# A mixture-of-experts loop: VectorE's residual of the next tile's rows moves behind the product of this tile

## The chip, the cores and the metric

One NeuronCore of a Trainium2 chip runs the whole kernel. The metric is device microseconds of one execution, the median of three runs. The profile is one more execution, taken by the hardware profiler.

## The reference

The input `x` is 2 x 2048 tokens of 256 features (4096 tokens). Two layers follow each other. The first adds to x a state-space scan and a sign-weighted linear layer, both of a layer norm of x. The second adds a causal attention with position slopes, and a block of its own: rms norm, rotary attention, rms norm, then a mixture of 8 experts of which each token uses two:

```
logits = h @ gate_w.T;  topw, topi = top_k(softmax(logits), 2);  topw /= sum(topw)
for e in range(8):
    g = silu(h @ w13[e, :512].T) * (h @ w13[e, 512:].T)
    out += (g @ w2[e].T) * wfull[:, e:e+1]
return x + out
```

Only the last part, the loop over the experts, is touched here. All is float32.

## The kernel before

The program runs in stages: `front`, `middle`, `attention`, `after` (projections, routing and the scatter of each token's row to a place sorted by expert, in the DRAM tensor `expert_rows`), and `experts` (from L1857). Each engine has a program of its own, written out by hand; the order of instructions in it is the order in the source, and engines meet only in semaphores.

`experts` works through NTILES = 72 tiles of 128 sorted rows. The steps of tile n, by engine:

- SyncE: `load(n)` (L1912 to L1916) brings the rows into `x_in` (two buffers, n % 2). It waits until `turn_rows(n - 2)` and `tags(n - 2)` are done with that buffer. `store(n)` (L1919 to L1921) writes the result `y` back to `expert_rows`. In the loop the order is load(k+4), store(k), load(k+5), store(k+1), and so on. Each of the two reads the row number from a table into a register between its wait and its DMA.
- TensorE: `turn_rows(n)` (L1976) transposes the rows into the one bank `ps_h`; `up(n)` (L1989) multiplies them with w13 of the tile's expert, in three parts (high x high, high x low, low x high), into `ps_g` and `ps_u`; `turn_products(n)` (L2000) transposes g; `down(n)` (L2008) multiplies with w2 into the one bank `ps_y`. Its loop is, for each n: up(n), turn_rows(n+1), turn_products(n-1), down(n-2).
- ScalarE: `rows(n)` (L2048) copies `ps_h` rounded into `hT[0]`; `silu(n-1)` (L2054); `products(n-2)` (L2059) copies the turned g out of PSUM.
- VectorE: `low_rows(n)` (L2088) writes what the rounding left, `ps_h - hT[0]`, into `hT[1]`; it waits for `rows(n)`. `tags(n)` (L2095, L2096) keeps the token numbers and weights of tile n out of `x_in`. `product(n)` (L2101) is silu times `ps_u`. `result(n)` (L2108) takes `ps_y` times the weight into `y`; it waits for `down(n)`.
- GpSimd: the low parts of w13 for experts 2 to 7 (L1943), and then for each n an indirect DMA (L1950) that adds `y` of tile n to the output rows. It waits for `result(n)` and for the addition before to land, and with that it lets `tags` go on four buffers later (`s_ok`).

The waits that matter are these:

```
turn_rows(n):  pe.wait_ge(s_hT, n + AHEAD)        # low_rows(n - 1) done, ps_h free
up(n):         pe.wait_ge(s_hT, n + (1 + AHEAD))  # low_rows(n) done
down(n):       pe.wait_ge(s_y, n + AHEAD)         # result(n - 1) done, ps_y free
load(n):       sp.wait_ge(s_ht, n + 1);  sp.wait_ge(s_tag, n + 1)
```

AHEAD is 2, and each of these semaphores begins at 2. In the VectorE loop, tags(n), low_rows(n+1), product(n) and result(n-2) follow each other.

Of the kernel before, what the change touches and what calls it, by code (L numbers as in the profile page):

```python
# [1450 lines left out]
NTILES = TOK * 2 // TR + NE  # L1451
# [405 lines left out]
def experts(nc, A, M, out):  # L1857
# [5 lines left out]
    with ExitStack() as ctx:  # L1863
# [39 lines left out]
        @block.sync  # L1903
        def _(sp):
            for r in range(R):
                sp.sem_inc(s_st[r], 16)
            sp.sem_inc(s_tag, AHEAD)

            def rows_of(n):
                return sp.value_load(M["tile_rows"][0:1, ds(n, 1)], min_val=0, max_val=HSROWS // TR - 1)  # L1910

            def load(n, s):  # L1912

                sp.wait_ge(s_ht, n + 1)
                sp.wait_ge(s_tag, n + 1)
                sp.dma_start(x_in[s][:, :], hs_d[:, ds(rows_of(n), 1), :].rearrange("p o d -> p (o d)")  # L1916
                             ).then_inc(s_x[s], 16)

            def store(n, r):  # L1919
                sp.wait_ge(s_y, n + (1 + AHEAD))  # L1920
                sp.dma_start(hs_d[:, ds(rows_of(n), 1), 0:D].rearrange("p o d -> p (o d)"), y[r][:, :]  # L1921
                             ).then_inc(s_st[r], 16)

            for n in range(4):
                load(n, n % 2)
            with sp.Fori(0, NTILES // 4 - 1) as i:
                for r in range(R):
                    load(i * 4 + (r + 4), r % 2)
                    store(i * 4 + r, r)
            for n in range(NTILES - 4, NTILES):  # L1930
                store(n, n % R)
            sp.wait_ge(s_first, SUMMED)
            sp.wait_ge(s_add, NTILES * 16)
            sp.dma_start(out[0:P, :], sum0[:, :]).then_inc(s_first, 16)
            sp.wait_ge(s_first, STORED)
# [140 lines left out]
        @block.vector  # L2076
        def _(dve):
            v = nc.vector
            dve.sem_inc(s_up, AHEAD)
            dve.sem_inc(s_g, AHEAD)  # L2080
            dve.sem_inc(s_y, AHEAD)
            dve.sem_inc(s_hT, AHEAD)

            def low_rows(n, s):

                dve.wait_ge(s_hi, n + 1)
                high = hT[0][s][:, :, :].rearrange("p k t -> p (k t)").bitcast(F32)
                v.tensor_tensor(hT[1][s][:, :, :].rearrange("p k t -> p (k t)"), ps_h[:, 0:D], high,  # L2088
                                ALU.subtract).then_inc(s_hT, 1)

            def tags(i, n, s, r):

                dve.wait_ge(s_x[s], i * 16 + 16)
                dve.wait_ge(s_ok, n + 1)
                v.tensor_copy(token[r][:, :], x_in[s][:, D:D + 1])  # L2095
                v.tensor_copy(weight[r][:, :], x_in[s][:, D + 1:D + 2]).then_inc(s_tag, 1)  # L2096

            def product(n, s):
                dve.wait_ge(s_si, n + 1)
                dve.wait_ge(s_gt, n + 1)  # L2100
                v.tensor_tensor(g[s][:, :], si[s][:, :], ps_u[s][:, :], ALU.mult).then_inc(s_g, 1)  # L2101

            def result(i, n, r):
                dve.wait_ge(s_dn, n + (1 + AHEAD))

                dve.wait_ge(s_st[r], i * 16 + 16)
                dve.wait_ge(s_ok, n + 1)
                v.tensor_scalar(y[r][:, :], ps_y[:, 0:D], weight[r][:, :], None, ALU.mult).then_inc(s_y, 1)  # L2108

            for i in range(OWN_LOW * KD):  # L2110
                dve.wait_ge(s_raw[i // KD], RAW[i // KD])
                v.tensor_tensor(low[:, i, :], low[:, i, :].bitcast(F32), w13[:, i, :].bitcast(F32),
                                ALU.subtract).then_inc(s_low, 1)
            low_rows(0, 0)
            for n in range(2):
                tags(0, n, n, n)
                low_rows(n + 1, 1 - n)
                product(n, n)
            with dve.Fori(0, NTILES // R - 1) as i:
                for o in range(R):  # L2120
                    n = i * R + (o + 2)
                    tags(i * 2 + (o + 2) // 2, n, o % 2, (o + 2) % R)
                    low_rows(n + 1, 1 - o % 2)
                    product(n, o % 2)
                    result(i, i * R + o, o)
            i = NTILES // R - 1
            for o in range(2):
                n = NTILES - 2 + o
                tags(n // 2, n, o, (o + 2) % R)
                if n + 1 < NTILES:  # L2130
                    low_rows(n + 1, 1 - o)
                product(n, o)
                result(i, n - 2, o)
            for o in range(2, R):
                result(i, i * R + o, o)
            dve.wait_ge(s_last, 32)
            v.tensor_tensor(sum0[:, :], last[0][:, 0:D], M["res0"][:, :], ALU.add).then_inc(s_first, 1)  # L2137
            dve.wait_ge(s_first, 1)
            v.tensor_tensor(sum0[:, :], sum0[:, :], last[1][:, 0:D], ALU.add).then_inc(s_first, 1)  # L2139
# [131 lines left out]
```

## Time and profile before

| | |
|---|---|
| median of 3 runs | 2615.59 us (2615.48 to 2619.51) |
| profiled execution, its own time | 2615.48 us |
| its span, first to last instruction | 2613.6 us |
| TensorE busy | 2339.5 us (90%) |
| VectorE busy | 1918.1 us (73%) |
| ScalarE busy | 1515.9 us (58%) |
| GpSimd busy | 577.7 us (22%) |
| mean granted TensorE clock | 0.950 of full |

The span is cut by stages: the experts' loop begins about 2200 us after the start and takes the last 410 us. 1.9 us of the execution's time lie outside the span. Times in rows are microseconds from the span's start; SPq and POOLq are the parts of SyncE and GpSimd that issue DMAs and handle semaphores.

### The profile page before, as it was taken

The page shows a single profiled execution, that of the slowest core. Times are in us where ns is not written, and L with a number is a line of the kernel's source. Part 1 is how long each engine was busy: PE and PEld are TensorE (multiplying, and loading weights), DVE is VectorE, ACT ScalarE, POOL GpSimd, SP SyncE. Part 2 cuts the span into 40 slices and gives each one's busy share as a digit, 9 for nine tenths or more (in the row PEclk, how much of TensorE's full clock was granted, in tenths as well). Part 3 has the DMA queues.
Part 4 walks back from the last instruction along what each step waited for, and adds up shares of the span by engine and source line. Part 5 has one row for each costly group of instructions (what it writes and reads, how often), then busy time and mean ns, then how long its engine had stood idle before and what let it go on. Part 6 is the DMA issues. An engine that isn't in the chain of part 4 may idle for free. (4 is left out here: it accounts for less than half of the span.)

```text
span 2613.6 us, 52877 instructions
## 1 busy us (share of the span) xinstructions
PE 2339.5 (90%) x18274; PEld 1272.9 (49%) x18275; DVE 1918.1 (73%) x4030; ACT 1515.9 (58%) x3290; POOL 577.7 (22%) x836
## 2 busy tenths in 40 slices
PE   3299986999999999999999999999997882899997
PEld 2155542444444444444444444444442652788886
DVE  6767666899999999999999999999991563233332
ACT  2033321787787787787787787777776551222221
POOL 4412100111111111111111111111000265523323
PEclk9599995899999999999999999999998995999999
DMA  4157673933433433322322322322102884344443
GB/s 153 60 169 213 203 198 54 134 74 74 79 75 72 81 75 71 68 53 48 68 53 48 69 53 47 69 53 46 33 30 87 280 271 166 78 76 77 76 77 69
DMA packets 169670, 246.99 MB, mean 94 GB/s; under 512 B 52196, under 2 KB 127092, under 8 KB 163408
## 3 DMA queue, kind: packets, MB, share of 16 engines
q0 software_dynamic: 37328, 107.98, 22.2%
q1 hardware_dynamic: 127136, 127.58, 17.6%
q10 hardware_dynamic: 4992, 8.55, 0.9%
q8 instruction: 138, 2.26, 0.4%
q14 instruction: 76, 0.62, 0.1%
HBM read 120.63 MB, written 122.36 MB: 93 GB/s over the span
## 5 line engine op out<-in xcount | busy, mean ns | idle before, releaser
L1410 DVE TENSOR_REDUCE a_mx<-banks 128x1 f32<-128x512 f32 (+3 forms) x2560 | 1379.8, 604 | 150.0 <-PE banks L1214 78.8
L1366 ACT ACTIVATE a_p<-banks 128x512 f32<-128x512 f32 (+3 forms) x2560 | 1177.3, 541 | 317.7 <-PE banks L1229 196.5
L1329 PE MATMUL banks<-a_p,a_v 128*32 128x512 f32 (+3 forms) x5120 | 599.8, 543 | 1.0 <-ACT a_p L1366 0.6
L1214 PE MATMUL banks<-a_k,a_q 48*128 48x512 f32 (+7 forms) x1600 | 340.3, 428 | 8.7 <-DVE a_mx L1410 1.9
L1229 PE MATMUL banks<-a_q,a_k 50*128 50x512 f32 (+7 forms) x1600 | 332.2, 426 | 11.3 <-ACT a_p L1366 4.6
L1214 PEld LDWEIGHTS banks<-a_k,a_q 52*128 52x128 f32 (+1 forms) x1600 | 155.0, 184 | 207.3 <-DVE a_mx L1410 165.9
L1229 PEld LDWEIGHTS banks<-a_q,a_k 54*128 54x128 f32 (+1 forms) x1600 | 152.4, 184 | 199.9 <-DVE a_mx L1410 144.9
L1214 PE MATMUL banks<-a_k,q 52*128 52x512 f32 (+7 forms) x944 | 215.3, 459 | 27.2 <-DMA a_k<-aug_rows 14.2
L1229 PE MATMUL banks<-q,a_k 54*128 54x512 f32 (+3 forms) x960 | 202.1, 434 | 10.4 <-ACT a_p L1366 6.0
L2048 ACT ACTIVATE e_hT<-banks 128x256 fp32r<-128x256 f32 x72 | 27.6, 383 | 311.6 <-PE banks L1976 311.6
L1989 PE MATMUL banks<-w,e_hT 128*128 x576 | 184.5, 422 | 9.4 <-DVE e_hT L2088 9.4
L1214 PEld LDWEIGHTS banks<-a_k,q 48*128 48x128 f32 (+1 forms) x944 | 96.6, 196 | 146.7 <-DVE a_mx L1410 109.1
L1950 POOL DMA_INDIRECT out_rows<-e_y,e_token x72 | 111.5, 1549 | 254.2 <-DVE e_y L2108 165.9
L2088 DVE TENSOR_TENSOR e_hT<-banks,e_hT 128x256 fp32r<-128x256 f32 x72 | 30.6, 424 | 174.7 <-ACT e_hT L2048 174.7
L1329 PEld LDWEIGHTS banks<-a_p,a_v 128*32 128x32 f32 x5120 | 102.9, 108 | 113.4 <-issue 64.1
L1229 PEld LDWEIGHTS banks<-q,a_k 54*128 54x128 f32 (+1 forms) x960 | 92.4, 188 | 132.8 <-DVE a_mx L1410 79.9
L2008 PE MATMUL banks<-w,e_gT 128*128 x576 | 136.6, 380 | 1.4 <-DVE e_y L2108 1.1
L1989 PEld LDWEIGHTS banks<-w,e_hT 128*128 128x128 f32 x576 | 110.1, 192 | 33.6 <-issue 10.7
L1203 PE MATMUL banks<-fill,before 64*128 64x64 bf16 x2048 | 125.9, 199 | 0.0
L1203 PE MATMUL banks<-fill,after 64*128 64x64 bf16 x2048 | 121.9, 197 | 0.0
L2008 PEld LDWEIGHTS banks<-w,e_gT 128*128 128x128 f32 x576 | 104.0, 191 | 13.3 <-issue 2.3
L1157 POOL DMA_DIRECT2D expert_rows<-a_zeros x132 | 98.8, 748 | 2.8 <-issue 2.8
(257 smaller groups left out, 2465.9 us busy)
## 6 DMA issues: line engine op xcount, KB each, us to landing
expert_rows<-a_zeros POOLq DMA_DIRECT2D x132, 258.0 KB, 5.4
e_x<-expert_rows SPq DMA_DIRECT2D x72, 129.0 KB, 3.0
a_k<-ka_parts POOLq DMA_DIRECT2D x36, 256.0 KB, 6.4
expert_rows<-e_y SPq DMA_DIRECT2D x72, 128.0 KB, 2.2
qa_parts<-m_part SPq DMA_DIRECT2D x16, 512.0 KB, 4.7
ka_parts<-m_part SPq DMA_DIRECT2D x16, 512.0 KB, 5.1
va_tiles<-m_va SPq DMA_DIRECT2D x8, 1024.0 KB, 5.3
qb_parts<-m_part SPq DMA_DIRECT2D x16, 512.0 KB, 4.7
```

The source lines that it names most:

```text
L1157: pool.dma_start(hs[:, i * FILL:(i + 1) * FILL, :], zeros[:, :, :]).then_inc(s_zs, 16)
L1203: ins = pe.matmul(outs[j][:, HALF * n:HALF * (n + 1)], steps[n][half, :], fill[half, :], start=False, stop=(n == 1))
L1214: ins = pe.matmul(outs[j][:, 0:w], q_op[o][part, p, qt * P:(qt + 1) * P], (keys or k_op[o])[part, kp, k0:k0 + w], start=True, stop=not dia ...
L1229: ins = pe.matmul(outs[j][:, c0:QB], k_op[o][part, kp, kt * P:(kt + 1) * P], q_op[o][part, p, qb * QB + c0:(qb + 1) * QB], start=True, sto ...
L1329: ins = pe.matmul(ps_o[VW * h:VW * h + VW, c0:QB], v_op[o][:, kt, hk * VW:hk * VW + VW], prob[:, (n * GH + h) % NPB, c0:QB], start=(kt == ...
L1366: nc.scalar.activation(prob[:, (2 * n + j) % NPB, c0:QB], ps[(slot + j) % RING][:, c0:QB], ACT.Exp, scale=SCALE).then_inc(s_ex, 1)
L1410: v.tensor_reduce(mx[:, j, p, qt, k0 // WIDE:k0 // WIDE + 1], ps[banks[j]][:, 0:w], AX.X, ALU.max).then_inc(s_md, 1)
L1950: pool.indirect_dma_start(out=out, out_offset=bass.IndirectOffsetOnAxis(ap=token[n % R][:, :], axis=0), in_=y[n % R][:, :], in_offset=None ...
L1989: ins = pe.matmul(bank[:, :], hT[c][s][:, k, :], of[:, ds(e * KD + k, 1), part * FFN:(part + 1) * FFN].rearrange("p o m -> p (o m)"), star ...
L2008: ins = pe.matmul(ps_y[:, 0:D], gT[s][:, f, :], w2[:, ds(e * FT + f, 1), :].rearrange("p o m -> p (o m)"), start=(f == 0), stop=(f == FT - 1))
L2048: nc.scalar.activation(hT[0][s][:, :, :].rearrange("p k t -> p (k t)"), ps_h[:, 0:D], ACT.Copy).then_inc(s_hi, 1)
L2088: v.tensor_tensor(hT[1][s][:, :, :].rearrange("p k t -> p (k t)"), ps_h[:, 0:D], high, ALU.subtract).then_inc(s_hT, 1)
```

## The change

In VectorE's program `low_rows` is issued one tile further ahead and stands behind `product` instead of ahead of it. Before, the loop body was tags(n), low_rows(n+1), product(n), result(n-2). Now it is tags(n), product(n), low_rows(n+2), result(n-2). Ahead of the loop, low_rows(1) and tags(1) are issued before product(0), and the last two tiles issue no low_rows. The other engines' programs, all waits and all buffers stay as they are.

```diff
             low_rows(0, 0)
+            tags(0, 0, 0, 0)
+            low_rows(1, 1)
+            tags(0, 1, 1, 1)
             for n in range(2):
-                tags(0, n, n, n)
-                low_rows(n + 1, 1 - n)
                 product(n, n)
+                low_rows(n + 2, n)
             with dve.Fori(0, NTILES // R - 1) as i:
                 for o in range(R):
                     n = i * R + (o + 2)
                     tags(i * 2 + (o + 2) // 2, n, o % 2, (o + 2) % R)
-                    low_rows(n + 1, 1 - o % 2)
                     product(n, o % 2)
+                    low_rows(n + 2, o % 2)
                     result(i, i * R + o, o)
             i = NTILES // R - 1
             for o in range(2):
                 n = NTILES - 2 + o
                 tags(n // 2, n, o, (o + 2) % R)
-                if n + 1 < NTILES:
-                    low_rows(n + 1, 1 - o)
                 product(n, o)
                 result(i, n - 2, o)
```

## Rows read from the trace of the kernel before

**Rows 1.** Timeline of TensorE, the row transpose of tile 6.

```profile
2250.14 0.38 PE L1976 MATMUL banks<-ident,e_x 128*128 128x128 f32 x2
```

**Rows 2.** All row transposes by their line: duration, first and last start.

```profile
L1976 PE MATMUL banks<-ident,e_x x144: 269/272/448, 2209.4 to 2586.1; 128*128 128x128 f32 x144
```

**Rows 3.** Busy time of each engine in a stretch of the loop.

```profile
2260.00:2426.00 166.00, 166.00 (x837) 141.10 (x836) 58.04 (x160) 43.59 (x96) 50.80 (x33) 1.00 0.42 77
```

**Rows 4.** Timeline of all engines, one tile in the steady loop.

```profile
2301.81 0.38 PE L1976 MATMUL banks<-ident,e_x 128*128 128x128 f32 x2
...
2302.72 0.42 DVE L2088 TENSOR_TENSOR e_hT<-banks,e_hT 128x256 fp32r<-128x256 f32 x1 [2.43 <-ACT e_hT L2048]
...
2306.97 0.38 PE L1976 MATMUL banks<-ident,e_x 128*128 128x128 f32 x2
...
2307.62 1.89 PE L2008 MATMUL banks<-w,e_gT 128*128 x8
...
2307.80 0.42 DVE L2088 TENSOR_TENSOR e_hT<-banks,e_hT 128x256 fp32r<-128x256 f32 x1 [2.44 <-ACT e_hT L2048]
...
2308.30 0.69 DVE L2101 TENSOR_TENSOR e_g<-e_silu,banks 128x512 f32<-128x512 f32 x1
...
2309.55 0.48 DVE L2108 TENSOR_SCALAR e_y<-banks,e_weight 128x256 f32<-128x256 f32 x1 [0.57 <-PE banks L2008]
...
2310.21 0.15 DVE L2095 CAST e_token<-e_x 128x1 uint32<-128x1 f32 x1 [0.18 <-POOLq L1949]
```

**Rows 5.** Timeline of SyncE: store, load, store, load.

```profile
2310.85 0.35 SPq L1921 DMA_DIRECT2D expert_rows<-e_y  x1
2312.20 0.34 SPq L1916 DMA_DIRECT2D e_x<-expert_rows  x1
2316.01 0.35 SPq L1921 DMA_DIRECT2D expert_rows<-e_y  x1
2317.82 0.35 SPq L1916 DMA_DIRECT2D e_x<-expert_rows  x1
```

**Rows 6.** Timeline of the last tiles.

```profile
2584.70 1.55 POOL L1950 DMA_INDIRECT out_rows<-e_y,e_token  x1 [3.62 <-DVE e_y L2108]
...
2593.51 0.48 DVE L2108 TENSOR_SCALAR e_y<-banks,e_weight 128x256 f32<-128x256 f32 x1 [0.85 <-PE banks L2008]
...
2594.25 1.99 PE L2008 MATMUL banks<-w,e_gT 128*128 x8 [0.34 <-DVE e_y L2108]
...
2604.34 1.55 POOL L1950 DMA_INDIRECT out_rows<-e_y,e_token  x1 [3.47 <-DMA out_rows<-e_y,e_token]
```

**Rows 7.** Timeline of TensorE after it had waited for the rows of tile 3.

```profile
2226.47 0.44 PE L1976 MATMUL banks<-ident,e_x 128*128 128x128 f32 x2 [0.69 <-DMA e_x<-expert_rows]
...
2227.66 1.99 PE L2008 MATMUL banks<-w,e_gT 128*128 x8 [0.32 <-issue]
...
2232.27 0.38 PE L1976 MATMUL banks<-ident,e_x 128*128 128x128 f32 x2
```

**Rows 8.** The loads of `e_x` from 2300 to 2590 us: issue to landing.

```profile
DMA to landing us min/median/max: 2.1/3.0/3.6
```

**Rows 9.** DMA issues from 2317.5 to 2318.5 us: size and landing.

```profile
e_x<-expert_rows SPq DMA_DIRECT2D x1, 129.0 KB, 2.6
```

**Rows 10.** Busy time and clock in three stretches of the stage `after`.

```profile
2052.00:2056.00 4.00, 2.95 (x12) 1.13 (x13) 1.14 (x2) 2.11 (x9) 0.00 (x0) 1.00 0.40 120
2056.00:2060.00 4.00, 3.80 (x25) 3.33 (x24) 3.41 (x10) 3.69 (x7) 1.43 (x4) 1.00 0.97 301
...
2132.00:2136.00 4.00, 3.26 (x16) 1.50 (x16) 3.93 (x6) 1.39 (x4) 3.08 (x4) 0.71 0.48 168
```

**Rows 11.** The chain of waits: the first addition to the output rows.

```profile
2240.35 3.91 DMA out_rows<-e_y,e_token
```

**Rows 12.** Timeline: `up(5)` on TensorE.

```profile
2245.21 1.22 PE L1989 MATMUL banks<-w,e_hT 128*128 x2 [5.23 <-DVE e_hT L2088]
```

**Rows 13.** Timeline of SyncE: `load(6)`.

```profile
2245.47 0.34 SPq L1916 DMA_DIRECT2D e_x<-expert_rows  x1
```

In rows 3 and 10 the columns are: the stretch, its length, the busy time of TensorE, its weight loads, VectorE, ScalarE and GpSimd (with instructions), the granted TensorE clock, the DMA share and GB/s.

## The prediction

> **What bounds the kernel now.** I read the page's table of stages first, then busy time by stretches, then the chain of waits, then the timeline of one tile. The change touches only the experts' loop. There TensorE is busy for 166.00 of 166.00 us at a granted clock of 1.00, while VectorE has 58.04 us of work [rows 3]. The row transpose (I call its start T) of tile 6 is at 2250.14 [rows 1] and that of tile 71 at 2586.1, less 0.1 for the second of its two matmuls [rows 2]: 335.9 us for 65 tiles, 5.167 us a tile. So TensorE sets the pace and everything else has slack. What matters is how much slack each wait has, because the change spends it. In rows 4 T is 2306.97; `down` begins at T+0.65, `low_rows` at T+0.83 (T+0.91 in the tile before; I use 0.87), `product` 0.50 behind it, `result` at 2309.55, when its own `down` is over.
>
> **The change part by part.** No instruction is added or removed; 70 or so `low_rows` of 0.42 us and products of 0.69 us change places [rows 4], and VectorE's time does not count while it is a third busy. What counts is what is queued behind the instruction that waits.
>
> *product* no longer stands behind `low_rows`. It is wanted by `turn_products` a whole `up` later, at T+5.17+0.2, and was done at T+2.0. Getting it sooner is worth nothing.
>
> *low_rows(n+2)* now stands in front of *result(n-2)*. It needs the row transpose of tile n+2, which TensorE makes after `up(n+1)`. But result(n-2) could be had a full `up` before, right after down(n-2). And down(n-1), which is the next thing behind that row transpose, waits for result(n-2), since there is only one bank `ps_y`. So before, when T came, the result was long out of the way; now it only begins when `low_rows` ends.
>
> Cycle A, through TensorE. From T: low_rows starts at +0.87, takes 0.42 and is followed 0.07 later (the 0.50 between the starts of low_rows and product in rows 4), then result takes 0.48: it ends at T+1.84. A `down` that waited for a result began its first matmul 0.26 after the result's end (2593.51+0.48 to 2594.25) [rows 6]. So `down` begins at T+2.10 instead of T+0.65, a stall of 1.45 us with nothing on TensorE to cover it. From a `down` that began after a stall to the next row transpose took 2232.27-2227.66 = 4.61 us [rows 7], against 5.167-0.65 = 4.52 in the dense loop. Cycle A is 2.10+4.61 = 6.71 us a tile.
>
> Cycle B, through SyncE. store(k) waits for result(k), and load(k+5) stands behind it in SyncE's queue. Before, load(k+5) was issued at 2312.20, a little after the row transpose of tile k+4, and the rows were wanted one period later, at 2317.3: landed 3.0 us after issue, that left 2.1 us of slack. Now result(k) comes one row transpose later: it sits behind low_rows(k+4). So T of tile k+4 leads to T of tile k+5 by this path: result ends at +1.84; store issued 0.82 after the result's end (2310.03 to 2310.85) [rows 4, 5]; load 1.35 after the store (1.81 in one of four, where the loop turns) [rows 5]; landing 3.0, the median of loads that start beside an addition and a store, as they will here too [rows 8] (2.6 for the one that starts at 1.81 [rows 9], so both land about 4.37 after the store); and 0.05 to wake TensorE, my estimate. The sum is 1.84+0.82+4.37+0.05 = 7.08 us. The load's other wait, tags(k+3), ends some 0.4 after the result's end (2310.21 is 0.18 after it, then two copies) [rows 4], ahead of the store, and stays covered.
>
> The period is the longer of the two, 7.08: +1.91 a tile. This is the value I take; its lower bound is cycle A (the load hidden, 6.71, reached when loads land in less than 2.6 us; the fastest took 2.1 [rows 8]). Its upper bound takes the slowest landing, 3.6, each time: 7.7.
>
> On the length of a load, the Trainium skill (DMA: Bandwidth & Descriptors, Anatomy of one DMA) has a fit, on the software path, of about 2.0 us plus bytes over 436 GB/s. For 129 KB that is an estimate of 2.3 us, by which cycle B would be 6.4 and cycle A would rule, a time of about 2717. The trace's median is 3.0 us [rows 8], so it does not agree here.
>
> *The beginning.* low_rows(5) no longer stands behind tags(4), which waited until the first addition had landed, 2240.35+3.91 = 2244.26 [rows 11], since GpSimd was at the weights' low parts until then. up(5) waited 5.23 us for it and began at 2245.21 [rows 12]. Now it can begin before that. But load(6) still waits for tags(4) and is issued at 2245.47 [rows 13]; landing in 2.1 at best [rows 8], it lets the row transpose of tile 6 start at 2247.6 instead of 2250.14: -2.5 us. The first five tiles are kept by loads and GpSimd and I price them at nothing.
>
> *The end.* The last `low_rows` is for tile 71, behind result(67). The additions are a chain of their own: from 2584.70 to 2604.34 four steps, 4.9 us each [rows 6]. Before, the addition of tile 67 was issued at T71-1.3; now result(67) ends at T71+1.84 and its addition follows 0.83 later, T71+2.7. With the four steps as before, the end comes 3.9 us later against T71.
>
> **The sum.** -2.5 + 65 x 1.91 + 3.9 = +125.6 us on the profiled execution's own 2615.48, which is 0.1 below the median of the runs: 2741 us. Cycle A alone: -2.5 + 65 x 1.54 + 3.9 = +101.5, 2717 us. The upper bound, 7.7: +166, 2782.
>
> **The rivals.**
> *The load is hidden.* Same order, same stall at `down`, but loads land fast enough (under 2.6 us) since TensorE's slower pace leaves DMA queues emptier. For it: the fastest landed in 2.1. Against it: store, addition and load are issued at the same distances from `result` as before, so they meet as before. 2717 us.
> *The clock falls.* Each tile will have two pauses on TensorE, about 0.4 us ahead of the row transpose and 1.45 ahead of `down`, with only transposes between. For it: from 2132 to 2136, after a pause and small matmuls and transposes, the granted clock was 0.71 [rows 10]. Against it: from 2052 to 2060 there were pauses of 0.7, 0.4 and 0.2 us between transposes and the clock stayed 1.00 [rows 10]. At 1.2 GHz all through, the 4.61 us would be 9.2 and the period 11.3: +400 us; with half of each tile, +235 to 260, so about 2865. The Trainium skill (TensorE: Matmul & The Clock Gate, A second HAM failure mode) says that small idle times between groups, caused by cycling through PSUM, can make the clock swing between its levels. The trace does not bear this out in the stretch at 2052.
> *Not slower.* The order was the other way a cost: low_rows(5) behind tags(4) held TensorE for 5.23 us [rows 12]. If `result` were not what `down` waits for, or if it still came in time, only this gain would be left: between -2.5 and -5.2 us, 2610 to 2613. The point at which it decides: result must end by T+0.39. It can't start before low_rows ends at T+1.29, so this needs a wrong reading of the counters.
> *The change does nothing.* The same place: VectorE has 65% idle time, and a reader may count on it. It would need a second `ps_y` bank or a result ahead of low_rows.
>
> **How the numbers follow.** Load-bound near 2741: 0.64. Load hidden, 2717: 0.20. Clock falls: 0.07. Still slower than the forecast by more waits in SyncE's queue (up to the upper bound and beyond): 0.05. Not slower or nothing: 0.04. A measurement of this kernel tells about 0.2%, 5.2 us, from no change. Slower 0.96; of the 0.04, the gain of 2.5 us would be within 0.2%, so same 0.03 and faster 0.01. The range goes from a little under cycle A, 2708, to nearly the upper bound, 2775.
>
> **What would show it.** In the steady loop: T to T about 7.1 us instead of 5.167. The waits list TensorE L2008 on VectorE's `e_y` L2108 some 65 times, about 1.4 us each, and TensorE L1976 on the DMA of `e_x` as often, about 0.4 us each (absent if the load is hidden). On VectorE, L2108 starts within 0.1 us of the end of L2088. `e_x` is issued about 4.0 us after the row transpose. TensorE's share in the loop falls to about 73%, at clock 1.00. up(5) begins ahead of 2244. I am wrong if L2108 doesn't follow L2088, if loads land in about 2 us, or if the clock row shows less than 1.00.

## The result and the profile after

The changed kernel takes 2745.73 us (median of 4 runs, 2739.21 to 2746.79), the kernel before 2617.55 us beside it (2615.48 to 2622.52). The ratio is 1.0481, 95% interval 1.0458 to 1.0505: 128 us slower. The profiled execution has a span of 2743.1 us against 2613.6.

The page's line of busy time. TensorE's 45 us more are no new work: the instructions are the same 18274, and some matmuls are modelled longer after a pause.

```profile
PE 2384.8 (87%) x18274; PEld 1270.1 (46%) x18275; DVE 1905.7 (69%) x4030; ACT 1516.2 (55%) x3290; POOL 578.3 (21%) x836
```

The same stretch of the loop as [rows 3] (columns as there), and the two behind it:

```profile
2260.00:2426.00 166.00, 135.53 (x616) 101.80 (x615) 39.19 (x120) 32.56 (x72) 37.13 (x24) 1.00 0.31 56
2426.00:2586.00 160.00, 130.28 (x590) 97.17 (x589) 37.55 (x115) 31.32 (x69) 34.64 (x23) 1.00 0.31 56
2586.00:2720.00 134.00, 109.82 (x484) 82.73 (x484) 30.11 (x93) 24.51 (x54) 29.95 (x20) 0.97 0.31 56
```

In 166 us TensorE gets 616 matmuls done instead of 837, that is 74%, at the same clock of 1.00. Busy time alone says 82%, since a matmul's record is longer than what it occupies; the count of instructions is the better measure here.

The timeline of one tile in the steady loop, which answers to [rows 4] and [rows 5]. A tile begins at the row transpose L1976, T = 2399.73.

```profile
2399.73 0.44 PE L1976 MATMUL banks<-ident,e_x 128*128 128x128 f32 x2
...
2400.62 0.42 DVE L2088 TENSOR_TENSOR e_hT<-banks,e_hT 128x256 fp32r<-128x256 f32 x1 [5.03 <-ACT e_hT L2048]
...
2400.96 0.48 DVE L2108 TENSOR_SCALAR e_y<-banks,e_weight 128x256 f32<-128x256 f32 x1
...
2401.70 1.99 PE L2008 MATMUL banks<-w,e_gT 128*128 x8 [1.09 <-ACT e_gT L2059]
...
2402.25 0.35 SPq L1921 DMA_DIRECT2D expert_rows<-e_y  x1
...
2404.05 0.35 SPq L1916 DMA_DIRECT2D e_x<-expert_rows  x1
...
2406.42 0.44 PE L1976 MATMUL banks<-ident,e_x 128*128 128x128 f32 x2
...
2408.49 1.99 PE L2008 MATMUL banks<-w,e_gT 128*128 x8 [1.20 <-ACT e_gT L2059]
...
2409.04 0.36 SPq L1921 DMA_DIRECT2D expert_rows<-e_y  x1
...
2410.42 0.34 SPq L1916 DMA_DIRECT2D e_x<-expert_rows  x1
...
2410.51 0.73 PE L1989 MATMUL banks<-w,e_hT 128*128 x2
...
2413.39 0.39 PE L1976 MATMUL banks<-ident,e_x 128*128 128x128 f32 x2
```

L2108 (result) now comes directly behind L2088 (low_rows) and waits for nothing of its own; in [rows 4] the two were 1.75 us apart (2307.80 to 2309.55), the result held by its `down`. `down` begins at T+1.97 and T+2.07 instead of T+0.65. The store follows the end of the result by 0.81 to 0.84 us, and the load follows the store by 1.38 to 1.80 us. The load at 2404.05 was issued T+4.32 and T of the next tile is 2.37 us behind it: the row transpose takes its rows as they land, as the chain below shows for a later tile.

The chain of waits, the part for one tile, starting at result(k) (columns: start, length, what). It runs through `e_y`, SyncE's semaphores and register loads (SPq L1910, SPq L1921), and the load:

```profile
2414.58 0.49 DVE e_y L2108
...
2415.88 0.35 SPq L1921
...
2416.49 0.29 SPq L1910
...
2417.22 3.14 DMA e_x<-expert_rows
...
2420.41 0.45 PE banks L1976 x2
```

The load lands at 2420.36 and the row transpose that needs it begins 0.05 us later. The chain of the kernel before was TensorE's matmuls without a gap; here loads of about 3 us stand in it, 4% of the span in all, some 110 us. That is a little over half of the tiles. In the others the chain follows TensorE's matmuls, whose ends are modelled; the list of waits, which comes next, has TensorE's weight load waiting for the rows in 61 of the tiles.

What TensorE waited for, from 2260 to 2715 us (total, times, longest):

```profile
PEld banks L2008 <- issue: 88.9, 65, 1.4
PE banks L2008 <- ACT e_gT L2059: 73.8, 65, 1.2
PEld banks L1976 <- DMA e_x<-expert_rows: 35.1, 61, 1.5
PEld banks L1989 <- issue: 12.5, 30, 0.4
```

Two waits a tile, at `down` and at the row transpose. The list puts the wait at `down` down to ScalarE's copy `e_gT`. In the program down(n-2) needs the copy of tile n-2, a tile old by then; the copy that ends just before `down` is that of tile n-1. What it needs is the result, which ended 0.12 us ahead of that copy. The first experiment tests this.

The balance of the two spans, from the row transposes of tile 0, tile 6 and tile 71. In the kernel before they start at 2209.39, 2250.14 and 2585.97. After:

```profile
2212.85 0.66 PE L1976 MATMUL banks<-ident,e_x 128*128 128x128 f32 x2 [28.76 <-DMA e_x<-expert_rows]
...
2250.70 0.69 PE L1976 MATMUL banks<-ident,e_x 128*128 128x128 f32 x2 [2.87 <-DMA e_x<-expert_rows]
```

```profile
2711.81 0.44 PE L1976 MATMUL banks<-ident,e_x 128*128 128x128 f32 x2 [1.02 <-DMA e_x<-expert_rows]
```

| part | before | after | difference |
|---|---|---|---|
| up to tile 0 (not touched by the change) | 2209.4 | 2212.9 | +3.5 |
| tile 0 to tile 6 | 40.75 | 37.85 | -2.9 |
| tile 6 to tile 71, 65 tiles | 335.8 (5.167 each) | 461.1 (7.094 each) | +125.3 |
| tile 71 to the end of the span | 27.6 | 31.3 | +3.7 |
| sum | 2613.6 | 2743.1 | +129.5 |

The first line is scatter from execution to execution: in the runs below tile 0 starts anywhere from 2208.2 to 2216.9.

The 125.3 us are not all in the steady loop. Behind the pause of 2.87 us ahead of tile 6 the granted clock was at its lower level (0.50) for a few us, and it fell once more in tile 62; this tile and tile 6 took 8.31 and 8.77 us, 3.0 us more together than two tiles of the usual 7.04 (the median). In the kernel before the same fall lies ahead of tile 6, behind the 5.23 us that up(5) waited [rows 12], and so outside the 65 tiles. The clock (the last number but two) in two stretches of the changed kernel, then in one of the kernel before:

```profile
2252.00:2256.00 4.00, 3.25 (x9) 2.47 (x8) 1.56 (x5) 0.95 (x2) 1.55 (x1) 0.50 0.23 40
2644.00:2652.00 8.00, 6.30 (x25) 4.72 (x24) 1.64 (x5) 1.36 (x3) 1.55 (x1) 0.84 0.35 52
```

```profile
2244.00:2248.00 4.00, 2.79 (x7) 2.22 (x8) 1.55 (x5) 0.00 (x0) 1.56 (x1) 0.50 0.34 47
```

### The profile page after: what moved, and what is told of

Same layout as the page of the kernel before. It is cut to its first block and busy times, and to the rows that moved or that the text cites. A ratio compares the mean times of both kernels' runs of the same rounds, so it can differ in the third digit from the quotient of the medians.

```text
span 2743.1 us, 52877 instructions
## 1 busy us (share of the span) xinstructions
PE 2384.8 (87%) x18274; PEld 1270.1 (46%) x18275; DVE 1905.7 (69%) x4030; ACT 1516.2 (55%) x3290; POOL 578.3 (21%) x836
## 5 line engine op out<-in xcount | busy, mean ns | idle before, releaser
L2088 DVE TENSOR_TENSOR e_hT<-banks,e_hT 128x256 fp32r<-128x256 f32 x72 | 30.6, 424 | 369.0 <-ACT e_hT L2048 369.0
L2008 PE MATMUL banks<-w,e_gT 128*128 x576 | 147.2, 400 | 77.9 <-ACT e_gT L2059 76.8
L2008 PEld LDWEIGHTS banks<-w,e_gT 128*128 128x128 f32 x576 | 105.9, 194 | 106.6 <-issue 94.6
```

The lines of the kernel that those rows point to most:

```text
L2008: ins = pe.matmul(ps_y[:, 0:D], gT[s][:, f, :], w2[:, ds(e * FT + f, 1), :].rearrange("p o m -> p (o m)"), start=(f == 0), stop=(f == FT - 1))
```

## The experiments

Periods are (start of the row transpose of tile 71 less that of tile 6) / 65, from each kernel's profile. Times are medians, ratios against runs of the kernel before on the same chip. In short:

| kernel | us | ratio (95%) | us a tile |
|---|---|---|---|
| changed | 2745.7 | 1.0481 (1.0458 to 1.0505) | 7.09 |
| changed, two banks for `down` | 2736.6 | 1.0451 (1.0434 to 1.0469) | 6.99 |
| changed, load ahead of store | 2718.7 | 1.0387 (1.0370 to 1.0404) | 6.74 |
| changed, four buffers for `x_in` | 2708.1 | 1.0339 (1.0322 to 1.0357) | 6.64 |
| changed, four buffers and two banks | 2618.1 | 1.0006 (0.9996 to 1.0016) | 5.167 (from tile 7) |
| before, swap alone | 2642.3 | 1.0089 (1.0073 to 1.0106) | 5.57 |
| changed, result ahead of low_rows | 2627.1 | 1.0039 (1.0026 to 1.0052) | 5.38 |
| before, two banks | 2616.3 | 0.9997 (0.9988 to 1.0007) | 5.17 |
| result ahead, four buffers | 2615.1 | 0.9991 (0.9982 to 1.0000) | 5.167 (from tile 7) |
| result ahead, TensorE's loop of four | 2620.3 | 1.0004 (0.9995 to 1.0013) | 5.24 |

Tile 6 is long in most of these kernels (5.9 to 11.6 us), with TensorE waiting just ahead of it or within it, and at the lower clock behind most of these waits. Counted from tile 7 on, the periods are 7.07, 6.99, 6.70, 6.63, 5.17, 5.56, 5.34, 5.17, 5.17 and 5.22.

**Only the wait at `down` taken away.** Two PSUM banks take turns for its result.

```diff
-        ps_t, ps_h, ps_y = ps[4:7]
+        ps_t, ps_h = ps[4:6]
+        ps_y = ps[6:8]
 # down(n, s), which writes ps_y[s]; result(n) reads ps_y[n % 2]
-                pe.wait_ge(s_y, n + AHEAD)
+                pe.wait_ge(s_y, n + (AHEAD - 1))
```

> The changed kernel, but down(n) writes its result to one of two PSUM banks in turn, so it waits for result(n-2) instead of result(n-1). Theory (two cycles, the longer one rules): cycle A through down is gone, so down starts 0.65 us after the row transpose as in the kernel before, but cycle B through SyncE (result, store, load) is untouched at 7.09 us a tile, and the time stays at about 2745 us (within 5). Rival (the stall at down is the whole loss): the time returns to about 2617 us. Rival (the waits list is literal, down waits for ScalarE's copy e_gT): down still starts about 2.0 us after the row transpose.

Measured: 2736.6 us, 9 us less than the changed kernel, where at most 5 were expected, and not the 128 us of the whole loss. The two intervals overlap, so that even the 9 us are hardly clear of the noise; and in the two profiled executions some 3 us of the difference are the two tiles at a lower clock. The timeline of two tiles:

```profile
2404.23 0.44 PE L1977 MATMUL banks<-ident,e_x 128*128 128x128 f32 x2 [0.70 <-DMA e_x<-expert_rows]
...
2405.32 1.99 PE L2009 MATMUL banks<-w,e_gT 128*128 x8 [0.21 <-issue]
2405.54 0.47 DVE L2109 TENSOR_SCALAR e_y<-banks,e_weight 128x256 f32<-128x256 f32 x1
2405.54 0.61 ACT L2060 ACTIVATE e_gT<-banks 128x512 f32<-128x512 f32 x1
...
2408.23 0.34 SPq L1917 DMA_DIRECT2D e_x<-expert_rows  x1
...
2411.06 0.44 PE L1977 MATMUL banks<-ident,e_x 128*128 128x128 f32 x2 [0.69 <-DMA e_x<-expert_rows]
```

`down` begins at T+1.09, before the copy `e_gT` (2405.54 to 2406.15) and before the result (2405.54 to 2406.01). So it never waited for the copy, and the waits list named the wrong releaser. It did wait for the result in the changed kernel, as nothing else was altered. The row transpose now waits longer, 0.70 us, and eats nearly all that was freed: with cycle A gone, the load's cycle still takes 6.99, and a usual tile takes 7.00 us against 7.04. `down` did not come back to T+0.65 as I expected; it starts 1.1 to 1.2 after a row transpose that had to wait, as in [rows 7] (1.19).

**Only the load's lateness taken away, in two ways.** First SyncE issues load(k+5) ahead of store(k); then four buffers and a lead of six tiles.

```diff
-            for n in range(4):
-                load(n, n % 2)
-            with sp.Fori(0, NTILES // 4 - 1) as i:
+            for n in range(5):
+                load(n, n % 2)
+            with sp.Fori(0, NTILES // 4 - 2) as i:
                 for r in range(R):
-                    load(i * 4 + (r + 4), r % 2)
+                    load(i * 4 + (r + 5), (r + 1) % 2)
                     store(i * 4 + r, r)
```

> The changed kernel, but SyncE issues load(k+5) ahead of store(k) instead of behind it. Theory: the load is issued some 3.0 to 3.5 us after the row transpose instead of 4.0, lands before it is wanted, and cycle A alone is left: down 1.99 us after the row transpose and 4.61 us from there to the next, 6.60 us a tile, so 65 x 0.49 = 32 us less than the changed kernel, about 2713 us. Rival (the place in SyncE's queue does not matter, only the stall at down): 2745 us unchanged. Rival (cycle B is the whole loss): about 2617 us.

```diff
-        x_in = [sb(f"e_x{s}", [P, DR]) for s in range(2)]
+        x_in = [sb(f"e_x{s}", [P, DR]) for s in range(4)]
 # load(n) waits for turn_rows(n - 4) and tags(n - 4); SyncE: six loads, then
-                    load(i * 4 + (r + 4), r % 2)
+                    load(i * 4 + (r + 6), (r + 2) % 4)
                     store(i * 4 + r, r)
 # TensorE's loop is written out over four tiles instead of two
```

> The changed kernel with four buffers for x_in instead of two, and SyncE loading six tiles ahead. Theory: no row transpose waits for its rows, cycle A alone is left as in the kernel with the load first: 6.60 us a tile, about 2713 us. It tells whether anything but the load's lateness was between cycle A and the 7.09 us; if the load first was still a little late, this one is faster than it. Rival (TensorE's pace is set by something else in 7.09): 2745 us.

Measured: 2718.7 and 2708.1 us, within 6 us of the forecast on either side. In this stretch TensorE waits for no load any more; of its waits only that at `down` is left, in the second kernel (2300 to 2560 us):

```profile
PEld banks L2012 <- issue: 54.9, 40, 1.4
PE banks L2012 <- ACT e_gT L2063: 45.6, 40, 1.2
PEld banks L1993 <- issue: 3.8, 10, 0.4
```

The timeline of its tile from 2404.99 on:

```profile
2404.99 0.38 PE L1980 MATMUL banks<-ident,e_x 128*128 128x128 f32 x2
...
2406.90 1.99 PE L2012 MATMUL banks<-w,e_gT 128*128 x8 [1.09 <-ACT e_gT L2063]
...
2411.51 0.38 PE L1980 MATMUL banks<-ident,e_x 128*128 128x128 f32 x2
```

This is cycle A by itself: `down` at T+1.91, and 4.61 us from there to the next T, exactly the 4.61 of [rows 7]. The difference of 0.10 us a tile between the two kernels (0.07 from tile 7 on) was not forecast. Single periods show it: with the load first they alternate, 6.89 and 6.53 us; with TensorE's loop of four they run 6.84, 6.54, 6.62, 6.52. In the long tiles (6.89 and 6.84) it is 4.86 to 4.90 us from `down` to the next T instead of 4.61. So part of what the second kernel gains comes from its longer loop and not from its loads. In both, TensorE's weight loads of `up` sat idle with the reason "issue" for 0.4 us in one tile per turn of TensorE's loop (19 times in 39 tiles, 10 times in 40).

**Both taken away.**

> The changed kernel with both: four buffers for x_in and two banks for the result of down. The order in VectorE's program is still the changed one. Theory: both cycles are cut, TensorE is dense again at 5.17 us a tile, and the time is about 2614 us (2609 to 2622), all of the loss given back. Rival (the move has a third cost, in VectorE's order itself or in the clock): it stays above 2630 us.

Measured: 2618.1 us, ratio 1.0006. The order in VectorE's program is the changed one, and nothing is lost. From its timeline, T to T is 5.17 and `down` is back at T+0.65:

```profile
2403.43 0.38 PE L1981 MATMUL banks<-ident,e_x 128*128 128x128 f32 x2
...
2404.09 1.89 PE L2013 MATMUL banks<-w,e_gT 128*128 x8
...
2408.60 0.38 PE L1981 MATMUL banks<-ident,e_x 128*128 128x128 f32 x2
```

So the two waits make up the whole loss. Taking the wait at `down` away gives back 9 us, taking the load's lateness away 27 to 38, and both 128.

**The swap without the tile ahead.** In the loop of the kernel before, product(n) goes ahead of low_rows(n+1).

```diff
                     tags(i * 2 + (o + 2) // 2, n, o % 2, (o + 2) % R)
-                    low_rows(n + 1, 1 - o % 2)
                     product(n, o % 2)
+                    low_rows(n + 1, 1 - o % 2)
                     result(i, i * R + o, o)
```

> The kernel before with only the swap in the loop: tags(n), product(n), low_rows(n+1), result(n-2); nothing is issued a tile further ahead. Theory: result is not held up, but low_rows(n+1) now comes behind product(n) and up(n+1) waits for it: product ends 2.02 us after the row transpose, low_rows 0.45 later, up can start 0.25 to 0.35 after that, at 2.72 to 2.82, against 2.19 before. 0.53 to 0.63 a tile over 68 tiles is 36 to 43 us: about 2657 us. Rival (VectorE's order matters only through result): 2617 us.

Measured: 2642.3 us, 24 us slower than before, where 36 to 43 were expected: the mechanism is there, the size was too high. The timeline:

```profile
2405.21 0.38 PE L1976 MATMUL banks<-ident,e_x 128*128 128x128 f32 x2
...
2406.53 0.69 DVE L2101 TENSOR_TENSOR e_g<-e_silu,banks 128x512 f32<-128x512 f32 x1 [3.40 <-ACT e_silu L2054]
2407.14 0.42 DVE L2088 TENSOR_TENSOR e_hT<-banks,e_hT 128x256 fp32r<-128x256 f32 x1
...
2407.84 0.72 PE L1989 MATMUL banks<-w,e_hT 128*128 x2
...
2410.71 0.38 PE L1976 MATMUL banks<-ident,e_x 128*128 128x128 f32 x2
```

`up` starts at T+2.63 (2.77 in the other tile of the pair) where 2.72 to 2.82 were expected, because low_rows starts 0.61 after the start of product, 0.08 before its recorded end; and from the start of `up` to the next T it is 2.87 us against about 2.98 in the dense loop (5.167 less 2.19), perhaps since the restarted `up` has no tail of a `down` in front of it, which no run tests. Sum: 5.50 and 5.64, mean 5.57.

**The result ahead of low_rows.** The changed kernel with the two lines in the other order.

```diff
                     product(n, o % 2)
+                    result(i, i * R + o, o)
                     low_rows(n + 2, o % 2)
-                    result(i, i * R + o, o)
```

> The changed kernel with result(n-2) ahead of low_rows(n+2) in the loop: tags(n), product(n), result(n-2), low_rows(n+2). Theory: result is taken as soon as its down is over, down no longer waits. low_rows goes on time. Only tags(n+1) is still behind low_rows, 1.6 us after the row transpose, so the load is issued at about 2.4 and lands at 4.5 to 5.4, against a period of 5.17: between 5.17 and 5.45 a tile, 2614 to 2634 us. Rival (what costs is low_rows being one tile ahead, wherever result stands): about 2745 us.

Measured: 2627.1 us, inside the expected range. With result ahead of it, low_rows a tile ahead costs 10 us and no longer 128; the move's price is the place of `result`. The period is 5.38 against 5.167, 14 us over the 65 tiles (3 of them in tile 6, at the lower clock), and the stretch up to tile 6 is 2.9 us shorter. Single periods run 5.61, 5.17, 5.37, 5.17: every second tile is long, as often as TensorE's loop turns. Loads are issued at T+2.2 to T+2.6 and not at T+0.1 to T+0.6, as tags(n+1), for which they wait, stands behind low_rows(n+2); their rows land 0.4 to 1.4 us before they are used: 0.4 to 0.7 us in the tiles that take 5.6, about 0.9 in those that take 5.37. TensorE's weight loads between 2409 and 2412 us:

```profile
2409.74 1.59 PEld L2008 LDWEIGHTS banks<-w,e_gT 128*128 128x128 f32 x8
2411.73 0.34 PEld L1989 LDWEIGHTS banks<-w,e_hT 128*128 128x128 f32 x2 [0.40 <-issue]
```

**A second bank in the kernel before.** The edit of the first experiment, on the kernel before.

> The kernel before with two PSUM banks for the result of down. Theory: in the kernel before result is taken long before the next down, so a second bank frees nothing: 2617 us, within 5. Rival (the single bank already cost something): faster by more than 5 us.

Measured: 2616.3 us, ratio 0.9997: no difference. The single bank costs nothing until the result is late.

**What the last 10 us are.** The kernel with the result first, once with the four buffers, once with TensorE's loop over four tiles and nothing else.

> The changed kernel with result(n-2) ahead of low_rows(n+2), and four buffers for x_in with loads six tiles ahead. It asks what the 0.21 us a tile (5.38 against 5.167) of the kernel with the result first are: they are 0.40 us in every second tile, at the loop turn of TensorE's program. Theory: the loop turn is exposed because TensorE's sequencer waits for rows that land only just before they are used; with loads far ahead it keeps its lead and the period is 5.167 us, about 2616 us (2611 to 2620). Rival (the lead is lost by something else, or the loop turn always costs): 0.40 in every fourth tile, 5.27 us, about 2621 us, the same as the kernel with only the loop lengthened.

> The changed kernel with result(n-2) ahead of low_rows(n+2), two buffers for x_in as before, and TensorE's loop written out over four tiles instead of two. Theory (a loop turn costs 0.40 us when the sequencer has no lead): half as many turns, 5.27 us a tile, 6 to 7 us less than the 2627 us of the kernel with the result first. Rival (the 0.40 us has to do with the two buffers and not with the loop turn): still in every second tile, 2627 us.

Measured: 2615.1 us and 2620.3 us. With loads far ahead the period is 5.167 again, loop turn included. With the longer loop alone it is 5.24; its periods run 5.33, 5.17, 5.17, 5.17 most of the time. So the turn of TensorE's loop is exposed here by rows that land shortly before they are used, and lengthening the loop reduces it. Late rows are not the only way: in the changed kernel with four buffers rows land over 10 us ahead, and the turn shows all the same, as TensorE has waited at `down`. That its sequencer has lost its lead over the matmuls in both cases is an explanation that fits; the profile has no row that shows the lead. The 0.40 us a turn that I had assumed is too much for the second kernel: 0.16 in most turns. The kernel with result first and four buffers is the fastest of all, but its ratio of 0.9991 (0.9982 to 1.0000) can't be told from no change.

## Why the prediction was right, and which steps missed

The time was forecast as 2741 us and came out at 2745.7 (the profiled execution 2744.9; it began tile 0 3.5 us later than the kernel before). The loss was forecast as 125.6 us and is 128.2 between the medians.

- *TensorE sets the pace and the change spends slack*: right. Before, 5.167 us a tile; when both new waits are cut, 5.167 again with the changed order.
- *result(n-2) is held by low_rows(n+2), and down(n-1) by the result*: right. result starts 0.34 after low_rows starts. I had added 0.42 and a gap of 0.07; VectorE starts the next instruction 0.08 before the recorded end of the one before it. The result ends at T+1.64 to 1.80 (1.74 in the mean), not 1.84, and `down` starts at T+1.91 to 2.08, not 2.10.
- *Cycle A, 6.71*: alone it measures 6.64 and 6.74. Its 4.61 from `down` to T was exact outside the turns of TensorE's loop. The step left out was such a turn, 0.25 to 0.29 us in every second tile. That it about cancels the early start of result, about 0.14, is luck.
- *Cycle B, 7.08*: alone it measures 6.99. Terms: 0.82 to the store (0.82 forecast), 1.34 to 1.38 or about 1.8 to the load (1.35, 1.81), landing 3.0 at the median (3.0), and 0.04 to 0.05 from landing to TensorE (0.05). Their means add up to 7.02 with the result's end at T+1.74; the forecast was 0.06 above that, mainly in the result's end.
- *The period is the longer of the two cycles*: right for nearly every tile. In 59 of the 65 the row transpose begins within 0.06 us of the landing of its own rows, so cycle B decides, and a usual tile takes 7.04 us, against 7.00 with cycle B alone. The mean of 7.09 holds things that the prediction left out: the two tiles at the lower clock (3.0 us, 0.05 a tile) and four more in which the rows had landed 0.08 to 0.8 us before they were used. That 7.08 comes so near to 7.094 is partly luck, as the late end for the result covers these.
- *The beginning, -2.5, and the end, +3.9*: measured -2.9 and +3.7. up(5) did begin earlier against tile 0 (31.8 us behind it, 35.8 before), but not ahead of 2244: it started at 2244.69, since the stage itself began 3.5 us later in this execution.
- *What would show it*: the waits at L2008 are there 65 times, 1.1 us each and not 1.4, since the modelled records of the transposes cover part of the pause (the weight loads at L2008 sat idle for 88.9 us, 1.4 each). I had expected VectorE's `e_y` as the releaser; the list names ScalarE's `e_gT`. Waits for `e_x` are there 61 times on the weight loads, 0.6 us each. The clock was 1.00 from 2260 to 2586 and 0.97 behind it; the prediction had named less than 1.00 as a sign of being wrong, and the rivals below say what it cost.
- *The rivals*: "the load is hidden" is what the two kernels with earlier loads show, at 2718.7 and 2708.1 against the 2717 given. "The clock falls" did not happen as a lasting state: the granted clock was 1.00 for 326 us with two pauses in each tile. The swing between the two levels by small idle times that the Trainium skill describes (TensorE: Matmul & The Clock Gate, A second HAM failure mode) is not seen in that stretch. But the clock did fall for a few us behind the pause of 2.87 us ahead of tile 6, in tile 62 and in tile 71, the last, behind a pause of 1.02 us; the first two cost the 3.0 us above. `down` took 3.78 us in tile 6 and 3.03 in tile 62 instead of 1.99. "Not slower" needed result by T+0.39; it ends at T+1.64 at the earliest.
- The landing: 3.0 us in the changed kernel, 2.1 with the load ahead of the store, 3.4 with four buffers. The estimate of 2.3 us for 129 KB from the fit in the Trainium skill (DMA: Bandwidth & Descriptors, Anatomy of one DMA) is near the 2.1 of the load ahead of the store, and below the 3.0 that mattered for this change. That fit is for DMAs issued by GpSimd, and these are issued by SyncE.

## What to carry to other kernels

Before an instruction is moved within an in-order engine, look at what comes behind it in the new place: here the moved instruction cost nothing, but `result` stood behind it, `down` behind `result`, and the next load behind the store of that result. A wait that is new in a loop makes a cycle, and there can be several; work out each from its rows, and expect that removing one of two gives back a small part (9 us of 128 for the one, 27 to 38 for the other here) although both together are everything. When the waits list names a releaser that the program doesn't wait for, go by the program, and settle it with a second buffer.

## What the runs showed of the hardware

VectorE starts an instruction 0.08 us before the recorded end of the one ahead of it, when both are ready (result behind low_rows, low_rows behind product).

The turn of TensorE's loop has no visible cost in the dense loop: 5.167 us a tile with a loop of two tiles and with one of four. Where TensorE waits at `down` in every tile, the tile with the turn took 0.25 to 0.29 us more from `down` to the next row transpose. Where its rows had landed only 0.2 to 0.9 us ahead of their use, such a tile took 0.16 to 0.44 us more.

The granted clock stayed at 1.00 from 2260 to 2586 us with pauses of about 0.6 us (TensorE's weight loads, for the rows) and 1.1 us (at `down`) in each tile, and fell to 0.50 for some us at single pauses of 2.87 us (changed kernel) and 5.23 us (kernel before). It also fell once in a tile with pauses of 0.53 and 1.17 us (0.84 from 2644 to 2652 us); why there and not in the others stays open.

A load of 129 KB took 2.1 to 3.4 us at the median, with the same queue and size, in kernels that issue it at different moments relative to the store and the addition. The number of buffers alone does not set it: with four buffers it was 3.4 in the changed order and 2.1 with the result first. What sets it was not isolated.
